# Two hypergraph convolutions per sample: the first dense layer in matmuls of 512 columns in place of 256

### What does this kernel compute?

```python
def hypergraph_conv(x, adj, W, b):
    H = (adj != 0).astype(x.dtype)
    w = adj.reshape(N, -1)[:, :C]          # first row of adj
    xw = jnp.einsum('ncd,hd->nch', x, W)
    Dn = jnp.einsum('nce,ne->nc', H, w)
    Dn = jnp.where(Dn > 0, 1.0 / Dn, 0.0)
    Be = H.sum(axis=1)
    Be = jnp.where(Be > 0, 1.0 / Be, 0.0)
    m = Be[:, :, None] * jnp.einsum('nce,nch->neh', H, xw)
    out = Dn[:, :, None] * jnp.einsum('nce,neh->nch', H, m)
    return out + b

h = jax.nn.relu(hypergraph_conv(x, adj, W1, b1))     # W1: 512 x 256
h = layer_norm(h, gamma, beta)
y = hypergraph_conv(h, adj, W2, b2)                  # W2: 256 x 512
x = _layernorm(x + (y + x), axis=-1)
```

### What does the change do?

`hidden` no longer goes through two halves of the columns. Each matmul of the first dense layer writes the whole bank of 512 columns, so 12 matmuls stand where 24 stood. The order of the operands within a tile stays, and the wait for p_lo stays behind the four matmuls with p_hi of the first tile.

```diff
                 for t in range(CT):
                     at = slice(t * P, (t + 1) * P)
-                    for c in range(2):
-                        cols = slice(c * 2 * P, (c + 1) * 2 * P)
-                        for k in range(DT):
-                            for w in (w1_hi, w1_lo):
-                                pe.matmul(z_ps[t][:, cols], p_hi[:, k, at], w[:, k, cols],
-                                          start=(k == 0 and w is w1_hi), stop=False)
-                        if t == 0 and c == 0:
-                            wait(pe, p_lo_done, ones_(m, j))
-                        for k in range(DT):
-                            ins = pe.matmul(z_ps[t][:, cols], p_lo[:, k, at], w1_hi[:, k, cols],
-                                            start=False, stop=(k == DT - 1))
+                    for k in range(DT):
+                        for w in (w1_hi, w1_lo):
+                            pe.matmul(z_ps[t][:, :], p_hi[:, k, at], w[:, k, :],
+                                      start=(k == 0 and w is w1_hi), stop=False)
+                    if t == 0:
+                        wait(pe, p_lo_done, ones_(m, j))
+                    for k in range(DT):
+                        ins = pe.matmul(z_ps[t][:, :], p_lo[:, k, at], w1_hi[:, k, :],
+                                        start=False, stop=(k == DT - 1))
                     ins.then_inc(Z_tile, 1)
```

### What does the profiler show before the change?

One profiled execution on the slowest core, in us unless ns is written; L12 is line 12 of the kernel. 1 busy time (PEld: TensorE's weight loads), 2 busy tenths in 40 slices (PEclk: granted clock), 3 DMA queues, 4 the chain that ended last, 5 costly groups with the idle time before them and its releaser, 6 DMA issues.

```text
span 350.0 us, 10490 instructions
## 1 busy us (share of the span) xinstructions
PE 331.5 (95%) x2844; PEld 328.2 (94%) x2844; DVE 328.0 (94%) x1082; ACT 247.3 (71%) x588; POOL 214.6 (61%) x268
## 2 busy tenths in 40 slices
PE   1889999999999999999999999999999999999972
PEld 1879999999999999999999999999999999999971
DVE  3899999999999999999999999999999999999984
ACT  3476677777777777777778777777777777778644
POOL 3667755566776555577755556776555677755420
PEclk9999999999999999999999999999999999999997
DMA  7732222333331232343222234331232333210002
GB/s 221 187 77 76 63 75 78 88 96 105 105 102 65 85 92 76 104 105 105 76 89 75 87 93 105 105 99 67 88 91 75 105 105 105 75 60 16 32 33 90
DMA packets 31582, 31.27 MB, mean 89 GB/s; under 512 B 17968, under 2 KB 18640, under 8 KB 31568
## 3 DMA queue, kind: packets, MB, share of 16 engines
q1 hardware_dynamic: 31568, 31.11, 31.0%
HBM read 18.78 MB, written 8.39 MB: 78 GB/s over the span
## 4 chain that ended last, share of the span: by engine, by line
PE 90%; DVE 5%; DMA 2%; issue 1%; ACT 1%; SPq 0%; ACTq 0%; DVEq 0%
PE ys L436 16%; PE zr L410 16%; PE qs L453 8%; PE ys L441 8%; PE zr L415 8%; PE ps L392 8%; PE zr L424 7%; PE aps L379 4%; PE aps L377 4%; PE qs L458 4%; PE ps L397 4%; DMA w_in<-in_L_gnn_W_dram 2%; DVE r_lo L659 1%; PE zr L472 1%; DVE w_c L554 1%
## 5 line engine op out<-in xcount | busy, mean ns | idle before, releaser
L994 POOL TENSOR_TENSOR hb_hi<-ht,edge_inv 128x512 fp32r<-128x512 f32 x32 | 33.5, 1046 | 108.7 <-DVE edge_inv L729 108.7
L881 ACT ACTIVATE r<-v 128x512 f32<-128x512 f32 x64 | 40.5, 633 | 44.3 <-DVE v L577 44.3
L410 PE MATMUL zr<-w_hi,p_hi 128*128 128x256 f32 x256 | 64.4, 276 | 0.8 <-ACT p_hi L903 0.8
L410 PE MATMUL zr<-w_lo,p_hi 128*128 128x256 f32 x256 | 64.4, 276 | 0.0
L436 PE MATMUL ys<-w_hi,r_hi 128*128 128x256 f32 x256 | 61.4, 277 | 0.5 <-ACT r_hi L886 0.5
L436 PE MATMUL ys<-w_lo,r_hi 128*128 128x256 f32 x256 | 61.2, 276 | 0.0
L987 POOL TENSOR_TENSOR y_lo<-y,y_hi 128x256 fp32r<-128x256 f32 x64 | 47.4, 759 | 11.6 <-ACT y_hi L875 11.4
L577 DVE SCALAR_TENSOR_TENSOR v<-zr,node_inv,b_all 128x512 f32<-128x512 f32 x64 | 47.7, 745 | 3.3 <-PE zr L415 1.6
L415 PE MATMUL zr<-w_hi,p_lo 128*128 128x256 f32 x256 | 50.1, 277 | 0.0
L436 PEld LDWEIGHTS ys<-w_hi,r_hi 128*128 128x128 f32 x256 | 48.2, 188 | 0.9 <-issue 0.8
L410 PEld LDWEIGHTS zr<-w_hi,p_hi 128*128 128x128 f32 x256 | 48.0, 188 | 0.9 <-issue 0.9
(11 more groups left out here) (91 smaller groups left out, 987.8 us busy)
## 6 DMA issues: line engine op xcount, KB each, us to landing
adj_in<-in_adj_dram SPq DMA_DIRECT2D x32, 256.0 KB, 2.8
x_in<-in_x_dram SPq DMA_DIRECT2D x32, 256.0 KB, 2.6
out_dram<-out_sb SPq DMA_DIRECT2D x32, 256.0 KB, 2.0
w_in<-in_L_gnn_W_dram SPq DMA_DIRECT2D x2, 512.0 KB, 6.6
h_cols<-h SPq DMA_TRANSPOSE x30, 2.9
gamma_all<-in_L_gnn_gamma_dram SPq DMA_DIRECT2D x1, 256.0 KB, 7.2
b_all<-in_L_gnn_b_dram SPq DMA_DIRECT2D x1, 256.0 KB, 8.4
beta_all<-in_L_gnn_beta_dram SPq DMA_DIRECT2D x1, 256.0 KB, 8.4
```

The lines of the kernel that those rows point to most:

```text
L410: pe.matmul(z_ps[t][:, cols], p_hi[:, k, at], w[:, k, cols], start=(k == 0 and w is w1_hi), stop=False)
L881: act.activation(r[:, t, :], v[:, t, :], ACT.Relu).then_inc(r_tile, 1)
```

### How long did it take before?

| | |
|---|---|
| time, median of 3 runs | 351.95 us (351.78 to 352.3) |
| profiled execution: its own time, its span | 351.89 us, 350.0 us |
| TensorE matmul busy | 331.5 us, 95%, 2844 instructions |
| TensorE weight load busy | 328.2 us, 94% |
| VectorE busy | 328.0 us, 94% |
| ScalarE busy | 247.3 us, 71% |
| GpSimd busy | 214.6 us, 61% |
| mean granted TensorE clock | 0.995 of 2.4 GHz |
| chain that ended last | PE 90%; DVE 5%; DMA 2%; issue 1%; ACT 1% |
| of it, lines of `hidden` | L410 16%, L415 8% |

### What was expected?

The prediction took TensorE to bound the kernel where the change acts. Halving the first layer's matmuls was to save 12 x 6.7 = 80 ns per sample, 2.6 us over 32: 351.95 - 2.6 = 349.3 us, range 348.0 to 351.4 us.

### Faster or slower?

The edit cost 0.56% of the run time.

The kernel became slower: 354.33 us (median of 22 runs) against 352.26 us for the kernel before, timed beside it in as many runs. The ratio is 1.0056, with a 95% interval of 1.0041 to 1.007. The profiled execution has a span of 352.5 us and a mean granted clock of 0.996.

A forecast was written before the change was run, and what follows sets the result against it.

The forecast's parts named there:

- the side on which the time ended: Whole kernel: slower by over 0.2%, chance 0.06, against 0.81 for faster by over 0.2% and 0.13 for within 0.2%.
- TensorE bounds the kernel there: First dense layer: its matmuls lie in TensorE's unbroken stream, busy 50.00 of 50.00 us, so savings there shorten the end.
- VectorE has room: Steady state: VectorE idles 0.2 us per sample, so a 0.08 us gain fits; half lost would leave 1.3 us.
- the fixed cost: First dense layer: about 16 clocks (6.7 ns) per matmul; 12 fewer save 80 ns per sample, 2.6 us over 32.
- The way to a slower time that was named: First dense layer: wide matmuls at the adjacency build's 120 ns per 256 columns add 5.1 us, giving 357.1 us.

### Why was the prediction wrong?

The prediction was 349.3 us with a range of 348.0 to 351.4 us; the kernel took 354.33 us. It gave 0.06 to the side on which the time ended.

**The main cause.** A matmul of 512 four-byte columns is followed by the next one after 232.5 ns, two of 256 columns took 226.7 ns. Twelve of them in each of 32 slots are 12 x 5.8 ns x 32 = 2.2 us by this pace. By the starts in the trace the layer grew by 64 ns and a whole slot by 54 ns, 1.7 us over 31 slots, of a measured difference of 2.07 us. With only the width put back, and order and wait as in the changed kernel, it took 351.80 us (ratio 0.9995), and the matmuls started every 113.3 ns again.

**Right: TensorE bounds the kernel there.** It was busy for 50.00 of 50 us before and after. With the first layer's operands in bfloat16 the wide matmuls were 16.5 ns faster each, 0.20 us in a slot, and the mean slot fell by 0.18 us.

**Right: VectorE has room.** It had about 0.2 us of idle time in a slot and kept it (4.3 us between 100 and 300 us before, 4.7 us after, in front of the same three operations). The step didn't come into play, as there was no gain to absorb.

**Wrong: the fixed cost.** The failed step is "If a column needs one clock, about 16 clocks (6.7 ns) of each are a fixed cost of an instruction", from which 12 x 6.7 = 80 ns were to fall away per sample. The layer grew by 64 ns instead. One pace at one width can't be split into a part per column and a part per instruction. The runs give what was missing. With bfloat16 operands 512 columns take 216 ns, 2.7 ns over 512 clocks of 2.4 GHz, so if a column takes one clock there, 2.7 ns is all that can be fixed. By the Trainium skill, page "TensorE: Matmul & The Clock Gate", section "Wait — 56ns, not 53.3ns?", matmuls in a row start N / 2.4 GHz + about 2.5 ns apart, 215.7 ns at 512 columns. By that rule the bfloat16 run agrees (216 ns), and the four-byte matmuls of this kernel (232.5 ns) do not. With four-byte operands a wide matmul has 19.2 ns over 512 clocks (232.5 - 213.3), one of 384 columns 10 to 16 ns (170 to 176 ns, in a run that split each wide matmul into 384 and 128 columns), one of 256 columns 11.5 ns (118.2 ns) with the stationary tile moved by 64 bytes. A line through the paces at 256 and 512 columns has about 0.447 ns a column, which is 1.07 clocks, and 3.5 to 4 ns besides. It is a fit to two averages and not a mechanism: most of the excess grows with the columns, and widening doesn't take it away.

**Why the narrow matmul escaped this.** Its 113.3 ns are below that line (118 ns), and they need the layout. The kernel before has p, the stationary tile, 64 bytes off w1, the streamed one, modulo 128; with p moved by 64 bytes the narrow kernel went to 118.2 ns a matmul and 354.01 us (ratio 1.0057). The wide matmul gains nothing from the favourable place: its mean was 232.5 ns there and 232.4 ns with p moved, the time 354.33 and 354.19 us (ratios 1.0056 and 1.0055). Only the first of its twelve is followed after 226 ns, as long as two narrow ones; the others take 231 to 236 ns. So the change gave up 2 x (118.2 - 113.3) = 9.8 ns for each pair that the layout had won, and got back 2 x 118.2 - 232.5 = 3.9 ns; the balance is the 5.8 to 5.9 ns lost. That is the term that was mis-sized: 6.7 ns were to be saved on each pair. Where both shapes run with p moved 3.9 ns were, and in the layout of this kernel 5.8 ns were lost.

The layout is needed, but it isn't enough. With 256 columns and p in its favourable place, in the order of the changed kernel, the first sample's layer ran at 117.5 ns a matmul and all later ones at 113.3 ns. And the twelve matmuls of the second aggregation, whose tiles nothing moved, took 1,414 ns in the kernel before, 1,393 ns behind the wide layer and 1,373 ns behind the narrow one with p moved.

**The way to a slower time that was named.** It was that the wide matmuls run at the pace of the adjacency build, 120 ns per 256 columns (some of these matmuls have 258), which would have given 357.1 us. The direction was right and the reason near: 232.5 / 2 is 116.3 ns per 256 columns, so 24 x 3.0 ns x 32 = 2.3 us, where 5.1 us were priced. The rows had the warning in them. Matmuls of the same width and type started every 113 ns in one stage and every 117 to 120 ns in others, which a fixed cost of an instruction doesn't explain. It deserved far more than 0.06.

**What stays open.** Why a four-byte stream needs 1.07 clocks a column, and how the narrow matmul comes below it, isn't shown, nor why the pace of one stage depends on what ran before it, nor which of the two operands carries the excess. Traffic of the other engines is an unlikely cause: the pattern of the wide matmuls is the same in the last sample, where the DMA engines move nothing. That the address of the stationary tile alone changes the narrow pace fits a weight load and a stream that meet in the reads, but the loads last 187 to 189 ns in the trace either way, and a load that starts later would fit too. The Trainium skill, page "TensorE: Matmul & The Clock Gate", section "Step-by-step: what each phase is for", says that loading the next weights takes no read bandwidth from the running matmul. Read strictly, that would let one expect no change of pace from moving p. For the wide matmul the mean agrees (232.5 and 232.4 ns, and 231.8 ns with weight loads 54 ns shorter). For the narrow one the pace did change (113.3 and 118.2 ns), and the measurement decides that the address matters; it doesn't show that read bandwidth is the reason. Only one other offset was tried, and only for p.

### What carries over to other kernels?

Don't take the distance between starts minus the columns' clocks for a fixed cost of an instruction: two widths, or two operand types, are needed to separate what a column costs from what an instruction costs. When stages of the same kernel run the same shape at different paces, find out what sets the pace before the shape of the fast one is changed; it may sit in a favourable case (here one that needs an offset of 64 bytes) that the new shape doesn't have. In this kernel a wide four-byte matmul saved about 4 ns on two narrow ones at 118.2 ns, and cost 5.8 ns against two at 113.3 ns.

### What did the runs show of the hardware?

- A matmul of 512 columns starts every 216 ns with bfloat16 operands and every 232.5 ns with float32r operands, at a granted clock of 1.00 (2.4 GHz), with the same float32 output.
- 64 bytes in the address of the stationary tile change the pace of 256-column float32r matmuls from 113.3 to 118.2 ns, and leave the mean of 512-column ones where it was (232.5 and 232.4 ns). Without the move, in the run with only the width put back, 256-column ones ran at 117.5 ns in the first sample and at 113.3 ns in the others.
- Transposes of 128 columns start every 109 ns, twice what their 128 columns need at 2.4 GHz. The Trainium skill, page "TensorE: Matmul & The Clock Gate", section "LDWEIGHTS (loading the stationary operand)", gives a weight load as its columns / 1.2, which is 106.7 ns for 128 columns, an estimate; the 109 ns agree with a stream bound by its loads. The split into 384 and 128 columns fits that: a pair took 285 ns (109 + 176) in place of 232.5, and the one execution 374.15 us against 354.33 us for the wide kernel.
- A stage's pace can change with what ran before it: after the wide matmuls the last seven of the second aggregation ran at 113 to 114 ns a matmul in place of 118, and the first two of the second dense layer at 117 and 122 ns in place of 113, though neither stage was changed.
